# Rounded weights clipped by one Sign pass on ScalarE instead of a lift and a clip

## The chip, the cores and the metric

The kernel runs on one core of a Trainium2 chip. A core has TensorE (PE in the rows) for matrix products, VectorE (DVE), ScalarE (ACT) and GpSimd (POOL) for work on elements, and SyncE (SP), which here issues the transfers. Each engine has its own instruction queue and works through it strictly in the order in which the program was written; they meet only at semaphores. The metric is the device time of one execution in microseconds, lower is better.

## The reference

```python
def bit_linear(x, w, b):
    gamma_x = jnp.clip(jnp.max(jnp.abs(x), axis=-1, keepdims=True), 1e-05, None)
    scale_x = 127.0 / gamma_x
    x_dq = jnp.clip(jnp.round(x * scale_x), -128.0, 127.0) / scale_x
    ...
    gamma_w = jnp.clip(jnp.mean(jnp.abs(w)), 1e-05, None)
    w_dq = jnp.clip(jnp.round(w / gamma_w), -1.0, 1.0) * gamma_w
    ...
    return jnp.einsum('bsd,hd->bsh', x_ste, w_ste) + b
...
x = x + _L0_xattn_ref(_layernorm(x, axis=-1), L0_xattn_k, fside_S2_0, ctx_2048, ctx_2048, 8)
# _L0_ffn_ref: gate = silu(bit_linear(x, gate)); val = bit_linear(x, val); bit_linear(gate * val, out)
x = x + _L0_ffn_ref(_layernorm(x, axis=-1), ...)
```

`x` has the shape 16 x 128 x 256. The first half is a causal convolution of the products of channels (done with Toeplitz matrices), the second a gated network of 256 to 1024 to 256 whose three weight matrices are reduced to -1, 0 and 1 times one scale each (`w_dq`). The change touches only how `jnp.clip(jnp.round(w / gamma_w), -1, 1)` is formed.

## The kernel before, in words

The work is cut into 16 tiles of 128 rows by 256 columns. Per tile t: layer norm (`normalise1`, ACT), a transpose on PE and its copy back (`evacuate_vT`, ACT), all products of pairs (`pairs`, line 239, POOL, 128x1024 twice), the convolution (`conv`, six float32 products of 128x512 on PE), the products with the context (`product`, DVE, four times), a first addition (`fold`, line 267, POOL), the rest of the sum on PE (`mix`), the residual (`residual`, DVE), the second layer norm (`centre2`, `square2` on ACT, `rstd2_of` on POOL), quantising (`quantise_x`, ACT), its transpose (`transpose_xq`, PE), the gate and value products (`gate_val`, PE, on banks that ACT has filled with the bias in `seed_gate` and `seed_val`), `silu` (ACT), `hidden` and `max_hidden` (DVE), `quantise_hidden` and `row_integers` (ACT), a transpose by DMA (`transpose_rows`), and the output product (`project`, PE). The tiles are pipelined several deep. No scheduler decides anything: each engine's order is a list written out by hand, the tiles interleaved, and every hand-over has a semaphore of its own.

The weights are prepared once, between the first tiles. For each of the three matrices GATE, VAL, OUT (128x2048 in float32): the sum of absolute values, the scale, then `round_weights` on ACT (line 542), which multiplies by the inverse scale and adds `ROUND` = 3 x 2^22 so that the float32 addition rounds to an integer. What follows depends on the matrix. For GATE and VAL, `lift_weights` on ACT (line 550) takes Relu(w - ROUND + 1) into bfloat16. For OUT, `lift_weights` on DVE (line 936) does the same with an addition and a maximum. For all three, `clip_weights` on DVE (line 941) then takes min(w, 2) - 1 in place in bfloat16. The first `gate_val` waits for `w_ready` of GATE and VAL, the first `project` for that of OUT.

In ACT's list `lift_weights(GATE)` follows `round_weights(GATE)` and `lift_weights(VAL)` stands before `quantise_x(0)`; `round_weights(OUT)` stands before `silu(1, 0)`. In DVE's list the clips of GATE and VAL stand around `residual(1)`, `lift_weights(OUT)` behind `residual(3)` and `clip_weights(OUT)` behind `hidden(2, 1)`.

Of the kernel before, what the change touches and what calls it, by code (L numbers as in the profile page):

```python
# [8 lines left out]
P = 128  # L9
# [10 lines left out]
ROUND = float(3 << 22)  # L20
# [4 lines left out]
GATE, VAL, OUT = range(3)  # L25
# [7 lines left out]
def build(nc, x_d, ct_d, toep_d, skip_d, gw_d, vw_d, ow_d, bias_d, ob_d, ident_d, out_d):  # L33
    f32, bf16, i16 = mybir.dt.float32, mybir.dt.bfloat16, mybir.dt.int16
    ALU, ACT, AX = mybir.AluOpType, mybir.ActivationFunctionType, mybir.AxisListType
    ctx = ExitStack()
    with ctx:  # L37
        def sb(name, shape, dt=f32):
            return ctx.enter_context(nc.sbuf_tensor(name, shape, dt))

        def sem(name):
            return ctx.enter_context(nc.semaphore(name))

        def sems(name, n):
            return [sem(f"{name}{k}") for k in range(n)]
# [10 lines left out]
        ident16 = sb("ident16", [P, P], bf16)  # L56
        ones = sb("ones", [P, P])
        minus_half = sb("minus_half", [P, 2])
        lift = sb("lift", [P, 1])
        ob = sb("ob", [P, L])  # L60
        bias_rep = sb("bias_rep", [P, 2 * HIDDEN])
        w_raw = sb("w_raw", [P, 3, 2 * HIDDEN])
        w_abs = sb("w_abs", [P, 2 * HIDDEN], bf16)
        w_t = sb("w_t", [P, 3, 2 * HIDDEN], bf16)
# [60 lines left out]
        def val_bank(t, half):  # L125
            return {(LAST - 1, 1): y_late[0], (LAST, 0): mix_bank}.get((t, half), v_bank)
# [23 lines left out]
        step_gam_ready = sem("step_gam_ready")  # L150
        seed_gam_ready = sem("seed_gam_ready")
        rounded = sems("rounded", 3)
        lifted = sems("lifted", 3)
        w_ready = sems("w_ready", 3)
        bias_ready = sems("bias_ready", 2)
        stats_ready = sem("stats_ready")
# [50 lines left out]
        def wait(eng, s, n):  # L207

            if n > 0:
                eng.wait_ge(s, n)  # L210
# [44 lines left out]
        def wait_rows_free(eng, t):  # L255

            if t - 2 >= BY_DMA:
                eng.wait_ge(hqT_in_psum, t - 1 - BY_DMA)
            else:
                wait(eng, hqi_ready, t - 1)  # L260
# [109 lines left out]
        @block.gpsimd  # L370
        def _(pool):
            pool.memset(minus_half[:, :], -0.5)
            pool.memset(lift[:, :], 1.0 - ROUND)
            pool.memset(x2c[:, :, L:], L * (L * LN_EPS) ** 0.5)
            pool.memset(ones[:, :], 1.0).then_inc(setup_ready, 1)
            pool.wait_ge(setup_ready, 1)
# [153 lines left out]
        def _(act):  # L530
# [9 lines left out]
            def round_weights(n):  # L540
                act.wait_ge(inv_gam_ready, n + 1)
                act.activation(w_raw[:, n, :], w_raw[:, n, :], ACT.Copy, bias=ROUND,
                               scale=inv_gam[:, n:n + 1]).then_inc(rounded[n], 1)

            def lift_weights(n):

                act.wait_ge(rounded[n], 1)
                if n == 0:
                    act.wait_ge(setup_ready, 1)
                act.activation(w_t[:, n, :], w_raw[:, n, :], ACT.Relu, bias=lift[:, :])\  # L550
                   .then_inc(lifted[n], 1)

            def scale_bias(n):
                act.wait_ge(bias_in, 16)
                act.wait_ge(seed_gam_ready, n + 1)
                cols = slice(n * HIDDEN, (n + 1) * HIDDEN)
                act.activation(bias_rep[:, cols], bias_rep[:, cols], ACT.Copy,
                               scale=seed_gam[:, n:n + 1]).then_inc(bias_ready[n], 1)
# [5 lines left out]
            def normalise1(t):  # L564
                act.wait_ge(shift1_ready, t + 1)
                wait(act, vT_in_psum, t - 1)
                act.activation(v[:, t % 2, :], row(x_all, t), ACT.Identity, scale=rstd1_at(t),
                               bias=shift1[:, t % 2, :]).then_inc(v_ready, 1)

            def evacuate_vT(t):  # L570
                act.wait_ge(vT_in_psum, t + 1)
                if t >= 2:
                    wait_pairs(act, t - 2, 0)
                    wait_pairs(act, t - 2, 1)
                act.activation(vT[:, t % 2, :], z_bank[:, 0:L], ACT.Copy).then_inc(vT_ready, 1)  # L575
# [23 lines left out]
            def quantise_x(t):  # L599
                act.wait_ge(quant_x_ready, t + 1)  # L600
                wait(act, xqT_in_psum, t - 1)
                act.activation(xq[:, t % 2, :], x2c[:, t % 2, 0:L], ACT.Copy, bias=ROUND_BITS,
                               scale=quant_x[:, t % 2, :]).then_inc(xq_ready, 1)
# [7 lines left out]
            def seed_gate(t, half):  # L611

                bank_ = gate_bank(t, half)
                if t == 0 and half == 0:
                    act.wait_ge(bias_ready[GATE], 1)
                    act.wait_ge(banks_open, 1)
                if bank_ is y_late[2]:
                    act.wait_ge(prod_done[2], TILES)
                elif bank_ is y_late[1]:
                    act.wait_ge(prod_done[1], TILES)  # L620
                elif t == LAST:
                    act.wait_ge(silu_done[0], LAST)
                elif half:
                    act.wait_ge(silu_done[0], t + 1)
                else:
                    wait(act, silu_done[1], t)
                act.wait_ge(inv_ready, t + 1)
                act.activation(bank_[:, :], bias_rep[:, columns_of(half)], ACT.Copy,  # L628
                               scale=inv_x[:, t % 2, :]).then_inc(gate_seeded[half], 1)

            def seed_val(t, half):
                bank_ = val_bank(t, half)
                if t == 0 and half == 0:
                    act.wait_ge(bias_ready[VAL], 1)
                    act.wait_ge(banks_open, 1)
                if bank_ is y_late[0]:
                    act.wait_ge(prod_done[3], TILES)
                elif bank_ is mix_bank:
                    act.wait_ge(x2_ready, TILES)
                elif t == LAST:  # L640
                    act.wait_ge(hid_done[0], LAST)
                elif half:
                    act.wait_ge(hid_done[0], t + 1)
                else:
                    wait(act, hid_done[1], t)
                act.wait_ge(inv_ready, t + 1)
                first = HIDDEN + half * UNIT
                act.activation(bank_[:, :], bias_rep[:, first:first + UNIT], ACT.Copy,  # L648
                               scale=inv_x[:, t % 2, :]).then_inc(val_seeded[half], 1)
# [8 lines left out]
            def quantise_hidden(t):  # L658
                act.wait_ge(quant_h_ready, t + 1)
                wait_rows_free(act, t)  # L660
                act.activation(hq[:, t % 2, :], hid[:, t % 2, :], ACT.Copy, bias=ROUND_BITS,  # L661
                               scale=quant_h[:, :]).then_inc(hq_ready, 1)
# [31 lines left out]
            normalise1(2)  # L694
            evacuate_vT(2)
            round_weights(GATE)
            lift_weights(GATE)
            normalise1(3)
            round_weights(VAL)
            centre2(0)  # L700
            square2(0)
            abs_sum(OUT)
            scale_bias(GATE)
            lift_weights(VAL)
            quantise_x(0)
            evacuate_vT(3)
            seed_gate(0, 0)
# [20 lines left out]
            silu(1, 0)  # L728
            seed_gate(1, 1)
            seed_val(1, 1)  # L730
            quantise_hidden(0)
            evacuate_vT(5)
            silu(1, 1)
# [174 lines left out]
        def _(dve):  # L908
# [21 lines left out]
                dve.tensor_scalar(seed_gam[:, col], inv_gam[:, col], QMAX, None,  # L930
                                  ALU.mult).then_inc(seed_gam_ready, 1)

            def lift_weights(n):

                dve.wait_ge(rounded[n], 1)
                dve.tensor_scalar(w_t[:, n, :], w_raw[:, n, :], 1.0 - ROUND, 0.0,  # L936
                                  ALU.add, ALU.max).then_inc(lifted[n], 1)

            def clip_weights(n):
                dve.wait_ge(lifted[n], 1)  # L940
                dve.tensor_scalar(w_t[:, n, :], w_t[:, n, :], 2.0, 1.0, ALU.min,
                                  ALU.subtract).then_inc(w_ready[n], 1)

            def product(t, unit):
                half, part = unit // 2, unit % 2
                dve.wait_ge(y_ready[unit], t + 1)
                wait(dve, sum4_done[half], t)
                c = ct_all[:, t * L + half * P:t * L + (half + 1) * P]\
                    .rearrange("p (b i) -> p i b", i=NH)
                dve.tensor_tensor(  # L950
                    prod[:, unit * UNIT:(unit + 1) * UNIT]
                    .rearrange("p (i b j) -> p i b j", j=NH, b=B),
                    y_bank[(4 * t + unit) % 3][:, :].rearrange("p (i b j) -> p i b j", j=NH, b=B),
                    c[:, part * NH // 2:(part + 1) * NH // 2, :].unsqueeze(3)
                    .broadcast_to([P, NH // 2, B, NH]),
                    ALU.mult).then_inc(prod_done[unit], 1)
# [179 lines left out]
            range_of_x(0)  # L1136
            invert_x(0)
            quant_of_x(0)
            clip_weights(GATE)
            add_epsilon(5)  # L1140
            residual(1)
            shift1_of(4)
            clip_weights(VAL)
            stats_of(6)
            moments_of(6)
            product(2, 2)
# [36 lines left out]
            hidden(1, 1)  # L1183
            max_hidden(1)
            residual(3)
            lift_weights(OUT)
            moments_of(8)
            sum_skipped(4)
            max_x(3)
# [12 lines left out]
            quant_of_hidden(1)  # L1202
            product(5, 0)
            hidden(2, 1)
            clip_weights(OUT)
            max_hidden(2)
            stats_of(9)
            product(5, 1)
# [593 lines left out]
```

## Time and profile before

| what | value |
|---|---|
| median of 3 runs (lowest, highest) | 177.0 us (176.27, 179.31) |
| the profiled execution: its time, its span | 176.27 us, 174.5 us |
| PE busy | 161.8 us (93%), 765 products |
| ACT busy | 148.0 us (85%), 266 instructions |
| DVE busy | 147.6 us (85%), 407 instructions |
| POOL busy | 141.8 us (81%), 122 instructions |
| DMA | 16.20 MB, mean 93 GB/s |

The profile is of one execution. The span goes from the first to the last instruction of the core; 1.8 us of the execution's own time lie around it. Busy time is what instructions of an engine took; PE's ends are modelled, so a busy PE is not a PE at its peak. The granted clock of PE was full in every slice. A line such as L941 names the line of the kernel printed above.

### The profile page before, as it was taken

How to read it: one execution, taken by the hardware profiler on the slowest of the kernel's cores; microseconds unless marked ns; L12 is line 12 of the kernel's file. 1: busy time of each engine (PE TensorE's matmuls, PEld its weight loads, DVE VectorE, ACT ScalarE, POOL GpSimd, SP SyncE). 2: the span in 40 equal slices, each digit the busy share in tenths (PEclk: the TensorE clock that was granted, in tenths of full speed). 3: DMA queues.
4: the chain of work that ended last, by engine and by line, in shares of the span. 5: the costliest groups of instructions: out<-in, count | busy, mean ns of one | idle time of the engine just before them, and what ended most of it. 6: DMA issues, size and time to landing. Idle time of an engine off the chain costs nothing.

```text
span 174.5 us, 3262 instructions
## 1 busy us (share of the span) xinstructions
PE 161.8 (93%) x765; PEld 93.2 (53%) x765; DVE 147.6 (85%) x407; ACT 148.0 (85%) x266; POOL 141.8 (81%) x122
## 2 busy tenths in 40 slices
PE   7999899799898999999999999999999999997672
PEld 7954444453444546464646464655556554664251
DVE  1499979789999989898999988989897899897883
ACT  2306999989989989898989898998989897999961
POOL 1257999999999999999999998999999989052400
PEclk9999999999999999999999999999999999999999
DMA  5899930401009310706043312121202003200102
GB/s 159 289 326 390 398 122 4 150 2 32 0 0 207 69 60 1 214 26 124 4 120 120 75 47 60 64 62 62 60 32 49 15 30 90 60 32 32 34 0 92
DMA packets 20611, 16.20 MB, mean 93 GB/s; under 512 B 13552, under 2 KB 18032, under 8 KB 20080
## 3 DMA queue, kind: packets, MB, share of 16 engines
q1 hardware_dynamic: 20592, 16.00, 30.3%
q8 instruction: 6, 0.10, 0.2%
q14 instruction: 13, 0.11, 0.2%
HBM read 10.75 MB, written 2.10 MB: 74 GB/s over the span
## 4 chain that ended last, share of the span: by engine, by line
POOL 44%; issue 20%; DVE 4%; POOLq 1%; PE 1%; ACT 1%; DVEq 0%
POOL kv L239 22%; POOL sum L267 9%; POOL skipped L411 5%; POOL x_all L420 4%; POOL rstd L398 3%; DVE hid L1034 1%; DVE hmax L1042 1%; POOLq L37 1%; POOLq L210 1%; POOL hq L438 1%; PE y_b L1624 1%; ACT hq L679 0%; ACT hqT L685 0%; DVE w_t L936 0%; DVE res L1076 0%
## 5 line engine op out<-in xcount | busy, mean ns | idle before, releaser
L239 POOL TENSOR_TENSOR kv<-vT,ct_all 128x1024 f32<-128x1024 f32 x29 | 64.7, 2237 | 3.6 <-ACT vT L575 3.4
L267 POOL TENSOR_TENSOR sum<-prod 128x512 f32<-128x512 f32 x30 | 38.6, 1291 | 0.1
L655 ACT ACTIVATE silu_g<-g_bank,scales 128x512 f32<-128x512 f32 x30 | 20.5, 683 | 3.7 <-PE v_bank L1588 2.8
L1034 DVE TENSOR_TENSOR hid<-v_bank,silu_g 128x512 f32<-128x512 f32 x30 | 20.5, 683 | 3.3 <-ACT silu_g L655 2.7
L1523 PE MATMUL y_a<-kv,toep 128*128 128x512 f32 x44 | 22.7, 597 | 0.0
L1523 PE MATMUL y_b<-kv,toep 128*128 128x512 f32 x42 | 21.7, 598 | 0.0
L1523 PE MATMUL y_c<-kv,toep 128*128 128x512 f32 x42 | 21.6, 595 | 0.0
L648 ACT ACTIVATE v_bank<-bias_rep,inv_x 128x512 f32<-128x512 f32 x30 | 20.4, 680 | 0.5 <-DVE hid L1034 0.3
L628 ACT ACTIVATE g_bank<-bias_rep,inv_x 128x512 f32<-128x512 f32 x30 | 20.4, 682 | 0.4
L1042 DVE TENSOR_REDUCE hmax<-hid 128x1 f32<-128x1024 f32 x16 | 19.4, 1212 | 0.2
L398 POOL TENSOR_TENSOR rstd<-var,minus_half 128x2 f32<-128x2 f32 (+1 forms) x16 | 10.7, 669 | 10.4 <-ACT squares L588 10.3
L1588 PE MATMUL g_bank<-w_t,xqT 128*128 128x512 bf16 x60 | 17.8, 379 | 1.1 <-ACT xqT L608 1.1
L1588 PE MATMUL v_bank<-w_t,xqT 128*128 128x512 bf16 x60 | 17.9, 379 | 0.0
L1537 PE MATMUL mix_bank<-ident,sum 128*128 128x128 f32 x120 | 17.3, 273 | 0.0
L950 DVE TENSOR_TENSOR prod<-y_b,ct_all 128x512 f32<-128x512 f32 x21 | 14.3, 682 | 1.8 <-PE y_b L1523 1.7
L950 DVE TENSOR_TENSOR prod<-y_a,ct_all 128x512 f32<-128x512 f32 x22 | 14.9, 679 | 0.9 <-PE y_a L1523 0.9
L1624 PE MATMUL o_bank<-w_t,hqT 128*128 128x256 bf16 x112 | 14.5, 273 | 0.4 <-ACT hqT L673 0.3
L1537 PEld LDWEIGHTS mix_bank<-ident,sum 128*128 128x128 f32 x120 | 14.1, 141 | 1.5 <-issue 0.8
L661 ACT ACTIVATE hq<-hid,quant_h 128x1024 f32<-128x1024 f32 x13 | 14.8, 1137 | 0.0
L411 POOL TENSOR_TENSOR skipped<-kv,skip_rep 128x256 f32<-128x256 f32 x16 | 14.1, 881 | 0.7 <-DMA skip_rep<-in_skip 0.7
L1624 PEld LDWEIGHTS o_bank<-w_t,hqT 128*128 128x128 bf16 x112 | 10.7, 98 | 7.1 <-issue 5.4
L950 DVE TENSOR_TENSOR prod<-y_c,ct_all 128x512 f32<-128x512 f32 x21 | 14.3, 681 | 0.1
(125 smaller groups left out, 337.8 us busy)
## 6 DMA issues: line engine op xcount, KB each, us to landing
x_all<-in_x SPq DMA_DIRECT2D x8, 256.0 KB, 3.2
ct_all<-in_ct SPq DMA_DIRECT2D x8, 256.0 KB, 3.7
toep<-in_toep SPq DMA_DIRECT2D x16, 128.0 KB, 2.1
out<-res SPq DMA_DIRECT2D x16, 128.0 KB, 1.8
w_raw<-in_gw SPq DMA_DIRECT2D x1, 1024.0 KB, 7.3
w_raw<-in_vw SPq DMA_DIRECT2D x1, 1024.0 KB, 10.2
bias_rep<-in_bias SPq DMA_DIRECT2D x1, 1024.0 KB, 10.9
w_raw<-in_ow SPq DMA_DIRECT2D x1, 1024.0 KB, 12.5
```

The costliest lines, as they stand in the source:

```text
L239: eng.tensor_tensor(o.rearrange("p (i b j) -> p i b j", i=NH, j=NH), vT[:, t % 2, half * P:(half + 1) * P].rearrange("p (b i) -> p i b", i=NH)
L267: eng.tensor_tensor(sum4[:, t % 2, columns_of(half)], src[:, 0:UNIT], src[:, UNIT:], ALU.add).then_inc(sum4_done[half], 1)
L411: pool.tensor_tensor(skipped[:, t % 2, :, :, :], own, skip_rep[:, t * NH:(t + 1) * NH].unsqueeze(1).unsqueeze(1) .broadcast_to([P, HALVES, ...
L628: act.activation(bank_[:, :], bias_rep[:, columns_of(half)], ACT.Copy, scale=inv_x[:, t % 2, :]).then_inc(gate_seeded[half], 1)
L655: act.activation(silu_g[:, columns_of(half)], gate_bank(t, half)[:, :], ACT.Silu, scale=scales[:, t % 2, 0:1]).then_inc(silu_done[half], 1)
L950: dve.tensor_tensor(prod[:, unit * UNIT:(unit + 1) * UNIT] .rearrange("p (i b j) -> p i b j", j=NH, b=B), y_bank[(4 * t + unit) % 3][:, :] ...
L1034: dve.tensor_tensor(hid[:, t % 2, columns_of(half)], val_bank(t, half)[:, :], silu_g[:, columns_of(half)], ALU.mult)\
L1042: dve.tensor_reduce(hmax[:, :], hid[:, t % 2, :], AX.X, ALU.max, apply_absolute_value=True).then_inc(hmax_ready, 1)
L1523: pe.matmul(bank_[:, :], toep[:, t % TOEPS, 0:P], k[:, half, cols], start=(half == 0), stop=True).then_inc(y_ready[unit], 1)
L1537: mm = pe.matmul(mix_bank[:, cols], sum4[:, t % 2, first:first + P], ident[:, :], is_transpose=True, start=False, stop=(i == NH // 2 - 1))
L1588: mm = pe.matmul(bank_[:, :], xqT[:, t % 2, c * P:(c + 1) * P], w_t[:, n, first:first + UNIT], start=False, stop=(c == HALVES - 1), skip_g ...
L1624: mm = pe.matmul(out_bank(t)[:, 0:L], hqT[:, t % 2, c * P:(c + 1) * P], w_t[:, OUT, c * L:(c + 1) * L], start=(c == 0), stop=(c == HCH - 1))
```

## The change

The rounded weights w are integers plus ROUND. Before, they were clipped in two steps (add 1 and take the maximum with 0; take the minimum with 2 and subtract 1). The change computes sign(w - ROUND) in one ACT instruction for each of the three matrices, with the constant -ROUND in a column of its own (`minus_round`, in place of `lift`). For an integer, its sign is the same as its clip to -1 and 1. The DVE functions `lift_weights` and `clip_weights`, their four calls and the semaphores `lifted` are gone; for OUT a call of the new ACT function is added before `quantise_hidden(0)`.

```diff
@@ def _(act):
-            def lift_weights(n):
+            def clip_weights(n):
                 act.wait_ge(rounded[n], 1)
                 if n == 0:
                     act.wait_ge(setup_ready, 1)
-                act.activation(w_t[:, n, :], w_raw[:, n, :], ACT.Relu, bias=lift[:, :])\
-                   .then_inc(lifted[n], 1)
+                act.activation(w_t[:, n, :], w_raw[:, n, :], ACT.Sign, bias=minus_round[:, :])\
+                   .then_inc(w_ready[n], 1)
@@
             round_weights(GATE)
-            lift_weights(GATE)
+            clip_weights(GATE)
@@
             scale_bias(GATE)
-            lift_weights(VAL)
+            clip_weights(VAL)
             quantise_x(0)
@@
             seed_gate(1, 1)
             seed_val(1, 1)
+            clip_weights(OUT)
             quantise_hidden(0)
             evacuate_vT(5)
@@ def _(dve):
-            def lift_weights(n):
-                dve.wait_ge(rounded[n], 1)
-                dve.tensor_scalar(w_t[:, n, :], w_raw[:, n, :], 1.0 - ROUND, 0.0,
-                                  ALU.add, ALU.max).then_inc(lifted[n], 1)
-            def clip_weights(n):
-                dve.wait_ge(lifted[n], 1)
-                dve.tensor_scalar(w_t[:, n, :], w_t[:, n, :], 2.0, 1.0, ALU.min,
-                                  ALU.subtract).then_inc(w_ready[n], 1)
@@
             quant_of_x(0)
-            clip_weights(GATE)
             add_epsilon(5)
             residual(1)
             shift1_of(4)
-            clip_weights(VAL)
@@
             residual(3)
-            lift_weights(OUT)
             moments_of(8)
@@
             hidden(2, 1)
-            clip_weights(OUT)
             max_hidden(2)
```

On ACT the list grows by one instruction, between the seed of the value bank for the second half of tile 1 and the quantising of tile 0's hidden row (vT, silu_g and scales behind it are `evacuate_vT(5)`, `silu(1, 1)` and `dequant_scales(2)`). Before:

```order
L655 ACTIVATE silu_g<-g_bank,scales 128x512
L628 ACTIVATE g_bank<-bias_rep,inv_x 128x512
L648 ACTIVATE v_bank<-bias_rep,inv_x 128x512
L661 ACTIVATE hq<-hid,quant_h 128x1024
L575 ACTIVATE vT<-z_bank 128x256
```

Now:

```order
L654 ACTIVATE silu_g<-g_bank,scales 128x512
L627 ACTIVATE g_bank<-bias_rep,inv_x 128x512
L647 ACTIVATE v_bank<-bias_rep,inv_x 128x512
L549 ACTIVATE w_t<-w_raw,minus_round 128x2048
L660 ACTIVATE hq<-hid,quant_h 128x1024
L574 ACTIVATE vT<-z_bank 128x256
```

Everything of ACT from `hq` on stands one place later. On DVE, at the same place in the program (behind the maximum of tile 1's hidden row), the 128x2048 instruction is gone. Before:

```order
L1042 TENSOR_REDUCE hmax<-hid 128x1
L1001 SCALAR_TENSOR_TENSOR x2,total2<-mix_bank,x_all 128x256
L936 TENSOR_SCALAR w_t<-w_raw 128x2048
L967 BN_AGGR moments<-stats 128x2
L986 TENSOR_REDUCE mix_bank<-skipped 128x32
```

Now:

```order
L1031 TENSOR_REDUCE hmax<-hid 128x1
L990 SCALAR_TENSOR_TENSOR x2,total2<-mix_bank,x_all 128x256
L956 BN_AGGR moments<-stats 128x2
L975 TENSOR_REDUCE mix_bank<-skipped 128x32
```

The start of ACT's list, with its one load of an activation table, reads the same but for line numbers. Now:

```order
L528 UNCONDITIONAL_BRANCH
L530 ACT_TABLE_LOAD
L566 ACTIVATE v<-x_all,shift1,first_rstd 128x256
```

No other ACT_TABLE_LOAD stands in the list of either program. The other three DVE instructions removed are the in-place clips; PE, POOL and SP keep their lists.

## Rows read from the trace of the kernel before

**Rows 1.** By stretch: us, busy of PE, PEld, DVE, ACT, POOL; clock, DMA share, GB/s.

```profile
44.00:58.00 14.00, 12.23 (x59) 6.49 (x58) 13.82 (x34) 13.28 (x26) 14.00 (x11) 1.00 0.30 66
58.00:157.00 99.00, 99.00 (x457) 56.07 (x455) 88.07 (x248) 90.53 (x171) 91.17 (x75) 1.00 0.25 65
```

**Rows 2.** Part 4 of the page, the chain that ended last, by engine.

```profile
POOL 44%; issue 20%; DVE 4%; POOLq 1%; PE 1%; ACT 1%; DVEq 0%
```

**Rows 3.** Timeline of PE, 60 to 175 us: start, us, engine, line, idle before.

```profile
65.70 0.59 PE L1588 MATMUL g_bank<-w_t,xqT 128*128 128x512 bf16 x2
...
74.93 0.59 PE L1588 MATMUL g_bank<-w_t,xqT 128*128 128x512 bf16 x2
...
121.08 0.59 PE L1588 MATMUL g_bank<-w_t,xqT 128*128 128x512 bf16 x2
...
158.56 0.61 PE L1595 MATMUL o_bank<-ident,hq 128*128 128x128 bf16 x8 [1.02 <-DVE res L1076]
```

**Rows 4.** Timeline of PE, 30 to 60 us.

```profile
32.09 0.61 PE L1588 MATMUL g_bank<-w_t,xqT 128*128 128x512 bf16 x2 [1.08 <-ACT xqT L608]
...
46.36 0.33 PE L1533 MATMUL mix_bank<-ident,term 128*128 128x128 f32 x1 [0.82 <-POOL sum L267]
...
46.96 0.28 PE L1572 MATMUL z_bank<-ident,xq 128*128 128x128 bf16 x2
...
55.17 0.29 PE L1572 MATMUL z_bank<-ident,xq 128*128 128x128 bf16 x2 [0.78 <-ACT xq L602]
...
57.54 1.03 PE L1624 MATMUL o_bank<-w_t,hqT 128*128 128x256 bf16 x8
```

**Rows 5.** Timeline of ACT, 16 to 62 us.

```profile
19.26 2.00 ACT L550 ACTIVATE w_t<-w_raw,lift 128x2048 bf16<-128x2048 f32 x1
21.17 0.59 ACT L567 ACTIVATE v<-x_all,shift,first_rstd 128x256 f32<-128x256 f32 x1
...
44.27 1.14 ACT L661 ACTIVATE hq<-hid,quant_h 128x1024 f32<-128x1024 f32 x1
...
46.33 0.50 ACT L602 ACTIVATE xq<-x2c,quant_x 128x256 f32<-128x256 f32 x1
...
51.66 0.69 ACT L648 ACTIVATE v_bank<-bias_rep,inv_x 128x512 f32<-128x512 f32 x1 [0.34 <-DVE hid L1034]
...
52.55 1.05 ACT L667 ACTIVATE hqi<-hq 128x1024 bf16<-128x1024 int16 x1
...
54.42 0.30 ACT L596 ACTIVATE scales<-step_gam,range_x 128x2 f32<-128x2 f32 x1 [0.17 <-DVE quant_h L1060]
```

**Rows 6.** Groups of instructions with their shapes: busy us, mean ns, idle before.

```profile
L550 ACT ACTIVATE w_t<-w_raw,lift 128x2048 bf16<-128x2048 f32 x2 | 4.0, 1994 | 0.0
L941 DVE TENSOR_SCALAR w_t<-w_t 128x2048 bf16<-128x2048 bf16 x3 | 2.9, 953 | 0.0
L936 DVE TENSOR_SCALAR w_t<-w_raw 128x2048 bf16<-128x2048 f32 x1 | 1.7, 1687 | 0.0
```

**Rows 7.** Timeline of DVE, 46 to 57 us.

```profile
46.38 0.67 DVE L1034 TENSOR_TENSOR hid<-v_bank,silu_g 128x512 f32<-128x512 f32 x1
...
48.62 1.69 DVE L936 TENSOR_SCALAR w_t<-w_raw 128x2048 bf16<-128x2048 f32 x1
...
50.95 0.68 DVE L1034 TENSOR_TENSOR hid<-v_bank,silu_g 128x512 f32<-128x512 f32 x1
...
55.52 1.17 DVE L941 TENSOR_SCALAR w_t<-w_t 128x2048 bf16<-128x2048 bf16 x1
```

**Rows 8.** Timeline of POOL, 46 to 62 us.

```profile
49.16 3.16 POOL L239 TENSOR_TENSOR kv<-vT,ct_all 128x1024 f32<-128x1024 f32 x1
...
56.09 2.61 POOL L239 TENSOR_TENSOR kv<-vT,ct_all 128x1024 f32<-128x1024 f32 x1
...
59.48 2.15 POOL L239 TENSOR_TENSOR kv<-vT,ct_all 128x1024 f32<-128x1024 f32 x1
```

**Rows 9.** The instructions of line 531: duration ns min/median/max, first and last start.

```profile
L531 ACT ACT_TABLE_LOAD  x1: 1283/1283/1283, 0.7 to 0.7; - x1
```

More of the change, by code:

```diff
@@ L58, in build @@
         minus_half = sb("minus_half", [P, 2])
-        lift = sb("lift", [P, 1])
+        minus_round = sb("minus_round", [P, 1])
         ob = sb("ob", [P, L])
@@ L152, in build @@
         rounded = sems("rounded", 3)
-        lifted = sems("lifted", 3)
         w_ready = sems("w_ready", 3)
@@ L372, in _ @@
             pool.memset(minus_half[:, :], -0.5)
-            pool.memset(lift[:, :], 1.0 - ROUND)
+            pool.memset(minus_round[:, :], -ROUND)
             pool.memset(x2c[:, :, L:], L * (L * LN_EPS) ** 0.5)
```

## The prediction, made blind

> **What bounds the kernel now.** I read busy time by stretch first. From 58 to 157 us PE is busy for 99.00 of 99.00 us, with 457 products; ACT has 90.53, DVE 88.07, POOL 91.17 [rows 1]. A modelled busy time can hide small gaps, so PE's timeline has to confirm it. There the gate product of tile 3, the next one and the one five tiles on start at 65.70, 74.93 and 121.08 us [rows 3]: 9.23 us for the first tile and (121.08 - 74.93) / 5 = 9.23 for the others. A queue that waited for anybody would not be that regular. The first idle time that the timeline names after the first output product (57.54 us [rows 4]) is the 1.02 us before the product at 158.56 [rows 3]. So for about 100 us PE does nothing but its own work and cannot catch up: **whatever delays PE before 57.5 us arrives at the end whole, and what is won there too**, so long as the other engines keep PE's pace. The chain of waits gives POOL 44% and PE 1% [rows 2]. Since POOL is nearly full as well and takes its work from banks that PE fills, the chain can run through either; the constant 9.23 us decides for PE.
>
> That leaves the stretch from 16 to 58 us, in which the change lies. In 44 to 58 us POOL is busy for 14.00 of 14, DVE for 13.82, ACT for 13.28 and PE for 12.23 [rows 1]. PE's idle time there is 0.82 us for a POOL sum (until 46.36), 0.78 us for ACT's `xq` (until 55.17), and a little before the first output product at 57.54 [rows 4].
>
> **GATE and VAL.** Relu becomes Sign on the same 128x2048 operand with the same form of bias: the row gives 1.994 us for Relu [rows 6], and I take the same for Sign, difference 0. DVE loses two clips of 953 ns on average, 1.9 us together [rows 6]. The first gate product was not waiting for them: it sat 1.08 us until ACT's `xqT` at 32.09 [rows 4]. ACT sets the pace of this stage and its list is unchanged, so the free DVE time becomes idle time: 0. Bounds: nothing lost, as nothing is added; 0.3 us won at most, if a product handed over earlier shortens a PE wait.
>
> **OUT, what DVE loses.** One lift, 1.69 us at 48.62, and one clip, 1.17 us at 55.52 [rows 7]. Neither is waited for by PE: the next row of DVE for ACT's sake is `hid` at 50.95, for which ACT had sat idle for 0.34 us until 51.66 [rows 5, 7].
>
> **OUT, what ACT gains.** One 128x2048 pass in front of `hq` at 44.27. A pass of this kind took 2.00 us at 19.26 and the next instruction started at 21.17 [rows 5], so the queue moves back by 1.91 us. Its input was rounded several instructions earlier, so it does not wait. Behind it stand, in order, `hq`, `vT`, `silu(1, 1)`, `scales`, `xq` of tile 2, and all later work of ACT.
> - `xq` of tile 2 moves from 46.33-46.83 to 48.24-48.74. PE's next instruction after `mix(3)` is its transpose, at 46.96 [rows 4], only 0.13 us after the old `xq`. It now starts at about 48.78: **PE is 1.8 us late**. The convolution and gate products behind it start 1.8 us late too.
> - DVE waits as well: `hid` of tile 1 moves from 46.38 to 48.2 (it needs `silu(1, 1)`). The vanished lift gives this back: before, DVE was past the lift at 50.23; now it passes that place at 50.5. Its next product for ACT, `hid` of tile 2, then waits for a silu that is itself 1.8 us late, and starts at about 52.45 instead of 50.95, 1.5 us late.
> - ACT's next seed waited 0.34 us for that `hid`; now it starts when `hid` ends, at 53.16 instead of 51.66 [rows 5]: ACT's lateness falls to 1.5 us here. The 0.17 us before `scales` at 54.42 is such a wait on DVE too, and DVE is 1.5 us late there.
> - `xq` of tile 3 and its transpose move from 55.17 to 56.7. PE, 1.8 us late, would be ready at 56.2, so its old gap of 0.78 shrinks to 0.5: PE is 1.5 us late.
> - `hqi` moves from 52.55 to 54.05, its DMA transpose with it, and the first output product from 57.54 [rows 4] to about 59.0: 1.5 us. After that PE never waits.
> - POOL starts its pairs of tile 5 later, since `vT` comes 1.9 us late, but works without being held up (below), and is level again by 58.7.
>
> How sure are the 1.5 us? From below, ACT's idle times in this stretch (0.34 and 0.17) and PE's spare 0.13, 0.78 and 0.28, if they all counted, would leave 1.91 - 0.51 - 0.28 = 1.1. From above it is the whole 1.9. I take **1.5**, as each step above gives it.
>
> One behaviour speaks for a gain. The POOL pairs that ran beside the lift took 3.16 us, those beside the clip 2.61, and undisturbed ones 2.15 [rows 8]: 1.0 and 0.5 us of POOL go back with the DVE instructions. The Trainium skill, page "SBUF — State Buffer", section "Who interferes with whom", says that a DVE tensor_scalar in a two-port mode holds the port pair of GpSimd, whose instruction then waits; by that rule 1.5 us come back on POOL, and the trace agrees. In the sum it counts as nothing, because POOL's relief meets an idle POOL: its pairs now wait 1.4 us for `vT`. If POOL set the end, the sum would be 1.5 us less than before.
>
> **Sum.** 176.27 + 0 + 1.5 = 177.8 us against the profiled execution, whose 176.27 us is the lowest of the three runs shown; their median is 177.0, on which the same sum gives 178.5. I forecast between them: **178.0**.
>
> **Rivals.**
> 1. *Hidden* (chance 0.13). ACT's extra 1.9 us is absorbed since DVE and POOL are freed: 176.3 to 177.0. For it: ACT is only 85% busy and DVE gives back 2.9 us. Against it: PE's transpose starts 0.13 us after `xq`, and nothing of DVE's relief lies before `xq`.
> 2. *POOL is the bound, faster* (0.06). The chain of waits gives it 44% [rows 2], and its pairs get 1.0 + 0.5 us back [rows 8]: 176.27 - 1.5 = 174.8. Against it are the constant 9.23 us.
> 3. *The delay grows, slower* (0.07). PE, ACT and DVE hand work to each other in a ring (`xq`, transpose, `xqT`, gate product, silu, `hid`). ACT is busy 90.53 of 99 us [rows 1], so it has 0.8 us a tile to regain its place. If the later transposes are reached late by ACT in each of two tiles, another 1 to 2 us goes: 179.3 to 180.3. It decides if PE idles again after the first output product, where it now has no gap.
> 4. *Table loads, slower* (0.03). If Sign is not in the table that Silu uses, ACT loads it before GATE's pass, goes back before the first silu, and again both for OUT: four loads at 1.283 us [rows 9] are 5.1, on an ACT that paces PE: 176.3 + 1.5 + 5.1 = 182.9. The changed list of ACT has one load, as before, which speaks against it. The Trainium skill, page "ScalarE: Activation LUTs", section "Table sets: the hidden batching unit", says that cheap functions such as relu, copy, identity and abs are in every set, and does not name sign there; the same page's 2.66 us for a switch would make it 10.6 us. No row here tells of Sign.
>
> **How the numbers follow.** The forecast with its bounds (1.1 to 1.9 on 176.3 to 177.0, so 177.4 to 178.9) has 0.71. The range of 176.3 to 179.8 takes in rival 1 and half of rival 3, and leaves out some 0.15 with scatter between runs. A measurement of this kernel tells about 2% from no change, which is 173.5 to 180.5. Faster by over 2% needs more than rival 2 gives: 0.02. Slower takes rival 4, the far end of rival 3 and scatter: 0.07. Within: 0.91.
>
> **What would show it.** In the changed profile: one Sign of 1.99 us near 44.3; the transpose of `xq` of tile 2 at 48.8, with about 1.8 us of idle PE before it that names ACT's `xq`; the first output product at 59.0; tiles still 9.23 us apart; POOL pairs of 2.15 us throughout; DVE busy for 4.5 us less, ACT for 2.0 more. I am wrong if the first output product is not late (rival 1), if it is late but the end is not (the bound is not PE), or if PE has gaps after 60 us (rival 3).

## The result, and the profile after

| | before | changed kernel |
|---|---|---|
| median of 12 runs each | 176.97 us | 179.38 us |
| lowest, highest | 176.27, 179.66 | 178.19, 182.05 |
| profiled execution, its span | 176.27, 174.5 us | 179.71, 177.9 us |

The ratio is 1.0146, with a 95% interval of 1.01 to 1.0193: slower, by less than 2%. The comparison leaves out one run of the changed kernel, at 182.05 us, and the five runs of the kernel before that took 179.07 us or more, so it sets both groups of the changed kernel, described next, against the shorter group of the kernel before alone.

The 12 runs of the changed kernel fall into two groups: six from 178.19 to 179.04 us, at a mean granted clock of 1.0, and six from 179.71 us up, at 0.99 or 0.987. Those of the kernel before fall into seven from 176.27 to 177.0 and five from 179.07 to 179.66. The profiled execution of the changed kernel is of its upper group, and the one before of its lower: their difference is 3.4 us, while the two lower groups (medians 178.4 and 176.7) are 1.7 apart. The experiments look for the cause of each upper group.

Busy time of the changed kernel, from part 1 of its page:

```profile
PE 162.6 (91%) x765; PEld 92.9 (52%) x765; DVE 144.0 (81%) x403; ACT 150.1 (84%) x267; POOL 140.0 (79%) x122
```

DVE has 3.6 us less than before, ACT 2.1 more, POOL 1.8 less. The 5.4 us less of busy time on DVE and POOL have not made the kernel shorter. The groups by line, with their shapes:

```profile
L549 ACT ACTIVATE w_t<-w_raw,minus_round 128x2048 bf16<-128x2048 f32 x3 | 6.0, 1993 | 0.0
L238 POOL TENSOR_TENSOR kv<-vT,ct_all 128x1024 f32<-128x1024 f32 x29 | 63.0, 2179 | 5.4 <-ACT vT L574 5.2 <-issue 0.2
```

Sign costs 1993 ns against the 1994 of Relu [rows 6]. POOL's pairs wait for ACT's `vT`.

The timeline of PE after, where [rows 4] were taken before (start, us; idle before and what ended it in brackets):

```profile
48.94 0.40 PE L1557 MATMUL z_bank<-ident,xq 128*128 128x128 bf16 x2 [1.67 <-ACT xq L601]
49.13 2.02 PE L1506 MATMUL y_a<-kv,toep 128*128 128x512 f32 x2
50.94 1.44 PE L1508 MATMUL y_a<-kv,toep 128*128 128x512 f32 x2
52.22 0.59 PE L1573 MATMUL g_bank<-w_t,xqT 128*128 128x512 bf16 x2
...
58.26 0.28 PE L1557 MATMUL z_bank<-ident,xq 128*128 128x128 bf16 x2 [0.50 <-ACT xq L601]
...
60.94 1.03 PE L1609 MATMUL o_bank<-w_t,hqT 128*128 128x256 bf16 x8 [0.42 <-DMA hqT<-hqi]
...
69.08 0.59 PE L1573 MATMUL g_bank<-w_t,xqT 128*128 128x512 bf16 x2
...
78.31 0.59 PE L1573 MATMUL g_bank<-w_t,xqT 128*128 128x512 bf16 x2
```

The transpose of tile 2's `xq` starts at 48.94 instead of 46.96, after 1.67 us of idle PE. Of the 1.98 us, 0.15 are an offset that the two executions had before 28 us, so 1.83 belong to the change. The two float32 pairs behind it take 2.02 and 1.44 us. In the kernel before they took 1.08 and 1.02:

```profile
47.07 1.08 PE L1521 MATMUL y_a<-kv,toep 128*128 128x512 f32 x2
47.99 1.02 PE L1523 MATMUL y_a<-kv,toep 128*128 128x512 f32 x2
```

The first output product starts at 60.94 instead of 57.54, 3.4 us late, and from there the tiles are 9.23 us apart again (78.31 - 69.08), as in [rows 3]; the span is 3.4 us longer. Why the products are slower stands in the stretches of that time (columns as in [rows 1], the granted clock last but two):

```profile
48.00:49.00 1.00, 0.06 (x1) 0.06 (x2) 0.67 (x1) 1.00 (x4) 1.00 (x1) 0.68 0.00 0
49.00:50.00 1.00, 1.00 (x3) 0.57 (x4) 0.91 (x2) 1.00 (x3) 1.00 (x2) 0.50 0.00 0
50.00:51.00 1.00, 1.00 (x3) 0.39 (x2) 0.97 (x5) 1.00 (x3) 1.00 (x2) 0.50 0.00 0
51.00:52.00 1.00, 1.00 (x3) 0.38 (x2) 0.64 (x2) 0.78 (x3) 1.00 (x1) 0.61 0.00 0
52.00:53.00 1.00, 1.00 (x5) 0.43 (x4) 0.00 (x0) 0.00 (x0) 1.00 (x2) 1.00 0.00 0
```

PE was idle, and its clock fell to 0.50, which is its level of 1.2 GHz, while it was idle; it stayed there for 2.8 us of the following work and was back at 1.00 (2.4 GHz) by 52. Half of that time is lost, and the two pairs show it: (2.02 - 1.08) + (1.44 - 1.02) = 1.4 us.

The same stall on ACT's timeline: the new pass, and what stands behind it.

```profile
44.43 1.99 ACT L549 ACTIVATE w_t<-w_raw,minus_round 128x2048 bf16<-128x2048 f32 x1
46.33 1.14 ACT L660 ACTIVATE hq<-hid,quant_h 128x1024 f32<-128x1024 f32 x1
48.38 0.50 ACT L601 ACTIVATE xq<-x2c,quant_x 128x256 f32<-128x256 f32 x1
```

`hq` starts 2.06 us and `xq` 2.05 us later than in [rows 5]; less the offset, 1.9. For `xq` of tile 3, ACT no longer waits for DVE, as it did in [rows 5], but for PE's value product:

```profile
56.94 0.69 ACT L654 ACTIVATE silu_g<-g_bank,scales 128x512 f32<-128x512 f32 x1 [0.28 <-PE v_bank L1573]
```

### The profile page after: what moved, and what is told of

Same layout as the page of the kernel before. It is cut to its first block, busy times and chain, and to the rows that moved or that the text cites. A ratio compares the mean times of both kernels' runs of the same rounds, so it can differ in the third digit from the quotient of the medians.

```text
span 177.9 us, 3259 instructions
## 1 busy us (share of the span) xinstructions
PE 162.6 (91%) x765; PEld 92.9 (52%) x765; DVE 144.0 (81%) x403; ACT 150.1 (84%) x267; POOL 140.0 (79%) x122
## 4 chain that ended last, share of the span: by engine, by line
POOL 42%; issue 25%; ACT 12%; DVE 7%; PE 6%; DMA 4%; POOLq 1%; SPq 1%; DVEq 0%; ACTq 0%
POOL kv L238 23%; POOL sum L266 8%; POOL skipped L410 5%; DMA w_raw<-in_gw 4%; POOL x_all L419 4%; ACT w_raw L541 3%; POOL rstd L397 2%; PE y_a L1506 2%; DVE hid L1023 2%; ACT silu_g L654 1%; PE y_a L1508 1%; ACT w_abs L536 1%; ACT xq L601 1%; ACT g_bank L627 1%; DVE hmax L1031 1%
## 5 line engine op out<-in xcount | busy, mean ns | idle before, releaser
L238 POOL TENSOR_TENSOR kv<-vT,ct_all 128x1024 f32<-128x1024 f32 x29 | 63.0, 2179 | 5.4 <-ACT vT L574 5.2
L266 POOL TENSOR_TENSOR sum<-prod 128x512 f32<-128x512 f32 x30 | 38.1, 1275 | 1.5 <-DVE prod L939 1.3
```

The source lines that it names most:

```text
L238: eng.tensor_tensor(o.rearrange("p (i b j) -> p i b j", i=NH, j=NH), vT[:, t % 2, half * P:(half + 1) * P].rearrange("p (b i) -> p i b", i=NH)
L266: eng.tensor_tensor(sum4[:, t % 2, columns_of(half)], src[:, 0:UNIT], src[:, UNIT:], ALU.add).then_inc(sum4_done[half], 1)
```

## The experiments

**Theory.** Only the pass for OUT costs: it delays ACT's queue, and PE with it, before PE's closed chain begins. When PE is idle for that long its clock may fall, which adds about 1.4 us. **Rivals:** the passes for GATE and VAL cost something too; the upper group has another cause than PE's idle time; the relief of DVE and POOL is worth something that OUT's pass hides.

### One part at a time

*Only GATE and VAL by Sign; OUT keeps its lift and clip on DVE.*

```diff
-            lift_weights(GATE)
+            clip_weights(GATE)      # ACT, Sign; the same for VAL
-            clip_weights(GATE)      # DVE; the same for VAL
```

> Sign on ScalarE for GATE and VAL alone; OUT is lifted and clipped on VectorE as before. Theory (only the pass for OUT costs, because it stands in ScalarE's queue ahead of the transpose of xq of tile 2): as before, ratio 1.000 within 0.003, PE's transpose of xq of tile 2 again at about 47.0 us. Rival (the two freed VectorE clips, or Sign itself, move something on the path): 0.5 us or more away from before, in either direction; Sign over 1.99 us would show it at once.

Measured: five runs from 176.4 to 177.2 and seven from 179.4 to 180.07 us; ratio 1.001 (0.9992 to 1.0028), which is that of the short runs. The part for GATE and VAL costs and brings nothing.

*Only OUT by Sign.*

```diff
             seed_val(1, 1)
+            clip_weights(OUT)       # ACT, Sign
             quantise_hidden(0)
...
-            lift_weights(OUT)       # DVE
...
-            clip_weights(OUT)       # DVE
```

> Relu and VectorE's clip for GATE and VAL as before; OUT by one Sign on ScalarE at the place of the change. Theory: all of the change's cost, 1.7 to 2.4 us more than before (ratio 1.010 to 1.015), the transpose of xq of tile 2 at about 48.8 us. Rival (the parts for GATE and VAL carry a share): less than 1.2 us.

Measured: 178.45 us median of 7, five of them from 177.72 to 178.71 at clock 1.0, two at 180.59 and 181.49 with 0.99 and 0.987; ratio 1.0079 (1.0051 to 1.0108). The ratio is of the five lower runs alone and lies under the expected 1.010 to 1.015; their median of 178.3 is that of the lower group of the changed kernel (178.4). So all of the cost is that of OUT, and the two groups come with it. The profiled execution is of the upper group. Its transpose waits as long as in the changed kernel, but here the clock is still full while PE is idle and falls only when PE has begun to work again:

```profile
49.42 0.29 PE L1579 MATMUL z_bank<-ident,xq 128*128 128x128 bf16 x2 [1.66 <-ACT xq L610]
```

```profile
48.00:49.00 1.00, 0.00 (x0) 0.00 (x0) 0.18 (x1) 1.00 (x4) 0.72 (x1) 1.00 0.00 0
49.00:50.00 1.00, 0.58 (x3) 0.52 (x4) 0.91 (x2) 1.00 (x3) 1.00 (x1) 0.80 0.00 0
```

The two pairs behind it take 1.96 and 1.87 us, so that here the clock takes (1.96 - 1.08) + (1.87 - 1.02) = 1.7 us.

### Is the upper group the clock?

*PE kept busy.* Seven float32 products of ones, into a bank that nobody reads then, stand before the transpose that waits.

```diff
+            def fill_stall(n):
+                pe.wait_ge(prod_done[3], 4)
+                for _ in range(n):
+                    pe.matmul(y_bank[0][:, 0:P], ones[:, :], ones[:, :], start=True, stop=True)
@@
             mix(3)
+            fill_stall(7)
             transpose_xq(2, 6)
```

> The changed kernel with 7 float32 128x128 products of ones (results unused, into the bank that the next convolution overwrites) put on PE ahead of the transpose of xq of tile 2, where it sat idle for 1.67 us. Theory (the profiled run lost a further 1.4 us because the granted clock fell to half after that idle time): the transpose is as late as in the changed kernel, but the clock stays full from 48 to 52 us and the convolution product behind it takes 1.1 us and not 2.0; the runs of about 180.3 us go, those of about 178.4 stay, so the median falls by 0.5 to 1 us against the changed kernel. Rival (the clock falls for another reason, for instance by time of the run): half of the runs still near 180.3, and the clock in the profile as low as before.

Measured: 178.8 us median of 6 (178.64 to 179.61), ratio 1.0119 (1.0096 to 1.0143). No run reached 180, and the mean clock was at least 0.997 in all. PE's timeline:

```profile
47.13 1.73 PE L1471 MATMUL y_a<-ones 128*128 128x128 f32 x14
...
49.05 1.08 PE L1511 MATMUL y_a<-kv,toep 128*128 128x512 f32 x2
49.97 1.02 PE L1513 MATMUL y_a<-kv,toep 128*128 128x512 f32 x2
...
59.92 1.03 PE L1614 MATMUL o_bank<-w_t,hqT 128*128 128x256 bf16 x8 [0.80 <-DMA hqT<-hqi]
```

The fill covers the stall, and the pairs behind it take 1.08 and 1.02 us: the 1.4 us are gone. They are not all won in this execution, because the output product now waits 0.80 us for the transpose by DMA, which took 4.5 us from issue to landing here, against 3.8 before.

*The pass twice.*

```diff
             seed_val(1, 1)
+            act.wait_ge(rounded[OUT], 1)
+            act.activation(w_t[:, OUT, :], w_raw[:, OUT, :], ACT.Sign, bias=minus_round[:, :])\
+               .then_inc(first_pass, 1)
+            act.wait_ge(first_pass, 1)
             clip_weights(OUT)
```

> The changed kernel with the Sign for OUT done twice in a row. Theory (PE has no spare time after 47 us, so every us of ScalarE's queue there reaches the end): a further 1.9 us on the changed kernel (ratio to before about 1.021 to 1.026), PE idle for about 3.6 us ahead of the transpose of xq of tile 2. Rival (the queue has slack that the first pass used up or that the second still finds): under 1 us more.

Measured: 182.71 us median of 6 (182.09 to 186.81), ratio 1.0337 (1.0292 to 1.0381), none with a clock over 0.991. The expected further 1.9 us was missed: against the lower group of the changed kernel (178.4) the second pass of 2 us cost 4.3, against its median of 179.38 it cost 3.3. The waiting transpose and the first output product on PE:

```profile
51.21 0.39 PE L1562 MATMUL z_bank<-ident,xq 128*128 128x128 bf16 x2 [3.70 <-ACT xq L602]
...
65.20 1.03 PE L1614 MATMUL o_bank<-w_t,hqT 128*128 128x256 bf16 x8 [1.79 <-DMA hqT<-hqi]
```

And the clock there:

```profile
49.00:51.00 2.00, 0.00 (x0) 0.00 (x0) 0.40 (x1) 2.00 (x5) 0.93 (x1) 0.50 0.00 0
51.00:53.00 2.00, 1.79 (x4) 0.97 (x5) 1.91 (x5) 2.00 (x5) 2.00 (x3) 0.50 0.00 0
53.00:55.00 2.00, 2.00 (x4) 0.57 (x3) 0.88 (x3) 1.05 (x4) 2.00 (x2) 0.50 0.00 0
55.00:57.00 2.00, 2.00 (x8) 0.99 (x7) 0.10 (x1) 0.79 (x2) 2.00 (x3) 0.92 0.00 0
```

After 3.70 us of idle time the clock is at 0.50 for the whole of 49 to 55 us in this execution, and the mean clock is 0.991 or less in each of the six runs. After 1.67 us the mean clock was 0.99 or less in 6 of 12 runs of the changed kernel (2 of 7 with OUT alone), with the fill in none of 6. So the fall follows PE's idle time, and becomes more frequent as that grows. The clock is not the whole of the extra time here: the transpose by DMA took 5.5 us from issue to landing in this execution, against 4.1 in the changed kernel, and the output product waits 1.79 us for it instead of 0.42. The Trainium skill, page "TensorE: Matmul & The Clock Gate", section "The HAM clock gate", says that a PE without enough work is set to half its clock and back again once it is busy; the stretches above agree, with 0.50 and the return to 1.00.

### What is the relief of DVE and POOL worth?

*OUT is neither rounded nor clipped:* ACT writes it scaled into bfloat16 in the place of `round_weights(OUT)`, so the weights of the output product are not those of the reference. ACT's list keeps its length, and DVE loses the lift and the clip.

```diff
-            round_weights(OUT)
+            act.wait_ge(inv_gam_ready, OUT + 1)
+            act.activation(w_t[:, OUT, :], w_raw[:, OUT, :], ACT.Copy,
+                           scale=inv_gam[:, OUT:OUT + 1]).then_inc(w_ready[OUT], 1)
...
-            lift_weights(OUT)
...
-            clip_weights(OUT)
```

> The kernel before without the lift and the clip of OUT on VectorE and with nothing in their place: ScalarE's rounding pass scales OUT straight into bfloat16, so the OUT weights are neither rounded nor clipped. It shows what VectorE's and GpSimd's relief are worth alone. Theory: 0 to 0.5 us less than the fastest runs of before (ScalarE's waits of 0.34 and 0.17 us on VectorE go), no runs near 179.5. Rival (GpSimd's 1.5 us of holding up are on the path, as its 44% in the chain of waits suggests): 1.5 us less or more than that.

Measured: 176.79 us median of 6 (176.42 to 178.18), ratio 1.0009 (0.9963 to 1.0055). PE's waits on its timeline:

```profile
54.81 0.29 PE L1572 MATMUL z_bank<-ident,xq 128*128 128x128 bf16 x2 [0.50 <-ACT xq L602]
...
57.75 1.03 PE L1624 MATMUL o_bank<-w_t,hqT 128*128 128x256 bf16 x8 [0.68 <-DMA hqT<-hqi]
```

The gap at `xq` of tile 3 shrinks from 0.78 to 0.50, but the output product waits for the transpose by DMA instead, and starts at 57.75, not earlier than the 57.54 of [rows 4]. Relief alone is worth nothing at the end. The gap of 0.50 is the same here, where PE has not stalled before, as in the changed kernel after its stall of 1.67 us and with the pass twice after its 3.70.

### Another place for the pass

*The Sign for OUT stands ahead of `quantise_hidden(1)`*, one tile later.

```diff
-            clip_weights(OUT)
             quantise_hidden(0)
...
             seed_val(3, 0)
+            clip_weights(OUT)
             quantise_hidden(1)
```

> The changed kernel with the Sign for OUT moved in ScalarE's list from ahead of quantise_hidden(0) to ahead of quantise_hidden(1), about 12 us later. Theory: the pass costs 1.0 to 1.6 us there (the first output product waits for it about 1 us, the next gate bank about 0.5 more), in waits of PE that are each too short for the clock to fall, so it lies at 177.7 to 178.4 without runs above 179.5. Rival (ScalarE has room for the pass later on): within 0.5 us of before.

Measured: 178.13 us median of 6 (177.82 to 178.44), ratio 1.0075 (1.004 to 1.0109). PE's waits:

```profile
58.64 1.05 PE L1609 MATMUL o_bank<-w_t,hqT 128*128 128x256 bf16 x8 [1.14 <-ACT w_t L549]
...
61.83 0.44 PE L1488 MATMUL z_bank<-ident,v 128*128 128x128 f32 x2 [0.42 <-ACT v L566]
```

The stall is split in two of 1.14 and 0.42 us, the upper group is gone (none of 6), and most of the cost of the lower group stays: 1.3 us by the ratio, against 1.7.

### The upper group of the kernel before

The profiled execution of the first experiment (GATE and VAL only) fell in its upper group, and OUT's path in it is that of the kernel before. DVE and POOL there:

```profile
48.91 3.82 DVE L936 TENSOR_SCALAR w_t<-w_raw 128x2048 bf16<-128x2048 f32 x1
```

```profile
49.45 2.16 POOL L239 TENSOR_TENSOR kv<-vT,ct_all 128x1024 f32<-128x1024 f32 x1
51.55 1.73 POOL L398 TENSOR_TENSOR rstd<-var,minus_half 128x2 f32<-128x2 f32 x1
```

In [rows 7, 8] the lift took 1.69 and the pairs beside it 3.16 us; here the pairs take 2.16 and the lift 3.82. The recorded starts do not show who came first: the lift's stands 0.54 us ahead of that of the pairs in both executions. But when the lift starts, POOL is still at the instruction ahead of the pairs, `skipped` (before, then here):

```profile
48.35 0.88 POOL L411 TENSOR_TENSOR skipped<-kv,skip_rep 128x256 f32<-128x256 f32 x1
```

```profile
48.64 0.87 POOL L411 TENSOR_TENSOR skipped<-kv,skip_rep 128x256 f32<-128x256 f32 x1
```

Before, the lift ends 1.08 us after the end of `skipped` (50.31 and 49.23), here 1.12 us after the end of the pairs (52.73 and 51.61). An estimate from these ends: the lift needs 1.1 us for itself, stands still for the 0.6 us until `skipped` is done, and then either goes ahead of the pairs or stands still for all of them too. Here PE then waits, 1.45 us for a bank that ACT fills late and 1.12 for `xq` of tile 3:

```profile
54.83 0.60 PE L1586 MATMUL v_bank<-w_t,xqT 128*128 128x512 bf16 x2 [1.45 <-ACT v_bank L648]
...
57.41 0.29 PE L1570 MATMUL z_bank<-ident,xq 128*128 128x128 bf16 x2 [1.12 <-ACT xq L602]
...
60.12 1.05 PE L1622 MATMUL o_bank<-w_t,hqT 128*128 128x256 bf16 x8 [0.46 <-DVE w_t L941]
```

The output product comes 2.6 us later than in [rows 4], and the span is 3.3 longer. Of the 0.7 us between the two, 0.5 are one more wait of PE for ACT, whose own list had waited 0.91 us for DVE's residual before:

```profile
65.33 0.59 PE L1586 MATMUL g_bank<-w_t,xqT 128*128 128x512 bf16 x2 [0.51 <-ACT g_bank L628]
```

So one of DVE and POOL holds the other up, and which it is seems open from run to run. To test that, POOL is made to come second, first beside the lift:

```diff
             skip_pairs(4)
+            pool.wait_ge(lifted[OUT], 1)
             pairs(5, 1)
```

> The kernel before with one wait more: GpSimd starts pairs(5, 1) only when VectorE's lift of OUT is done. In the profiled execution of before the lift took 1.69 us and these pairs 3.16; in the one of e1_gate_val_only the pairs of 2.16 us came first and the lift took 3.82. Theory (the two engines exclude each other there, and who comes first decides between runs of about 176.7 and about 179.5 us): the runs near 179.5 disappear or become rare, the lift takes 1.7 us in the profile, and the fastest stay at 176.3 to 176.9. Rival (the runs near 179.5 have another cause): 4 in 10 of the runs still lie there.

Measured: 176.86 us median of 6 (176.71 to 177.35), ratio 1.0007 (0.9973 to 1.0042). Then beside the clip as well:

```diff
             add_out_bias(2)
+            pool.wait_ge(w_ready[OUT], 1)
             pairs(6, 0)
```

> e5_pairs_after_lift with a second wait: pairs(6, 0) start only when VectorE's clip of OUT is done (it took 1.17 us in the profile of before, 2.38 in that of e1_gate_val_only). Theory: as e5_pairs_after_lift, within 0.3 us, since the clip is off the path in either order unless the first output product waits for it. Rival (the clip's order decides too): fewer runs near 179.5 than in e5_pairs_after_lift.

Measured: 176.83 us median of 6 (176.49 to 177.04), ratio 1.0 (0.9966 to 1.0035). The upper group is gone with the first wait, and the second adds nothing. In the first of the two, the lift and the pairs take 1.68 and 2.15 us, one behind the other:

```profile
49.02 1.68 DVE L937 TENSOR_SCALAR w_t<-w_raw 128x2048 bf16<-128x2048 f32 x1
```

```profile
50.78 2.15 POOL L239 TENSOR_TENSOR kv<-vT,ct_all 128x1024 f32<-128x1024 f32 x1 [1.16 <-DVE w_t L937]
```

The wait of 1.16 us on POOL costs nothing: without it, the same pairs took 3.16 us.

### The parts that pay, together

*Sign for GATE and VAL, OUT on DVE, POOL's pairs behind the lift* (the first experiment and the fifth together).

> Sign on ScalarE for GATE and VAL, OUT on VectorE as before (e1_gate_val_only), with GpSimd's wait for the lift of OUT ahead of pairs(5, 1) (e5_pairs_after_lift). Theory: nothing of the change's cost and none of the runs near 179.5: all runs between 176.4 and 177.4, median 176.8. Rival (the freed VectorE time or the added wait costs something): median over 177.3.

Measured: 12 runs from 176.42 to 177.56 us, median and mean 176.95; ratio 1.0019 (0.9993 to 1.0045) against the short runs of the kernel before. In this batch the kernel before had 5 of 23 runs from 176.49 to 177.24 and 18 from 179.16 to 180.01, a median of 179.29 and a mean of 178.89. So this version is level with its better runs and has none of the others; in the four kernels with this wait that is so for all 36 runs, the highest of which took 177.56. It has not been told from the kernel before with the wait alone (176.86), so the Sign passes add nothing to it.

*The transpose by DMA issued first.* With SP's two loads behind it, not ahead:

```diff
             load_toep(8)
+            transpose_rows(0)
             load_x(5)
             load_context(5)
-            transpose_rows(0)
```

On the version just described:

> e9_sign_gv_ordered, and SyncE issues the DMA transpose of tile 0's hidden row ahead of the loads of x and context for tiles 10 and 11, not behind them. Theory (the transpose took 3.8 us where it ran beside those loads and 2.8 elsewhere, and the first output product waits for it): the transpose lands about 1 us sooner, PE's 0.28 us of idle time ahead of the first output product goes, 0.2 to 0.3 us less than e9_sign_gv_ordered. Rival (another wait ends at the same time): within 0.1 us.

Measured: 176.95 us median of 12 (176.5 to 177.43), ratio 1.0006 (0.9982 to 1.003): nothing, where 0.2 to 0.3 us were expected. The transpose landed after 3.3 us instead of 3.8, but in neither of the two executions had the output product waited for it. On the changed kernel with the fill, where the output product waited 0.80 us for that transpose:

> e3_filled with the same order of SyncE. There the first output product waited 0.80 us for the DMA transpose. Theory: that wait goes, 0.5 to 0.8 us less than e3_filled, so about 178.1, which is the bare cost of ScalarE's pass without clock and without the transfer's delay. Rival: the first output product then waits for something else, within 0.2 us of e3_filled.

Measured: 178.06 us median of 6 (177.75 to 178.33), ratio 1.0077 (1.0047 to 1.0108). The first output product:

```profile
59.20 1.04 PE L1614 MATMUL o_bank<-w_t,hqT 128*128 128x256 bf16 x8
```

It starts without a wait, 0.72 us earlier than with the fill alone, and the median is 0.74 lower. Free of the clock and of the DMA, the pass for OUT costs 178.06 - 176.8 = about 1.3 us, where 176.8 stands for the lower group of the kernel before.

## Why the prediction was right, and what it missed

The forecast of 178.0 us missed the median of 179.38 by 1.4 us, within its range of 176.3 to 179.8. That the range held it was in part luck. The forecast with its own bounds reached only from 177.4 to 178.9, which holds five runs of the lower group but not the median. The room above was left for the rival *The delay grows*, which is not what happened, and the median lies between two groups of six runs each. The direction, the place of the stall and its size were foreseen, and what follows a stall was not. By steps:

- **PE's closed chain**: right. The constant 9.23 us did not decide it, as the prediction says: a queue that waits for the same thing in every tile would be as regular. The delays decide it. After the first output product the tiles keep 9.23 us, and in five executions with different delays (57.54, 59.20, 59.92, 60.94 and 65.20 us) that product and the end of the span moved together: spans of 174.5, 176.4, 176.8, 177.9 and 182.2, which leaves 116.9 to 117.2 us behind it each time. It is not closed at once in every version: with the Sign one tile later, and in the profiled execution with GATE and VAL alone, PE had one more wait (0.42 and 0.51 us) behind that product, and 117.9 and 117.7 us followed it.
- **GATE and VAL at 0**: right (ratio 1.001).
- **OUT's pass, PE 1.8 us late at tile 2**: right, 1.83, and the idle time before it names ACT's `xq`, as it should.
- **1.5 us late after tile 3**: right in size, and only in part as a mechanism. The gap shrank from 0.78 to 0.50 as forecast. But the forecast had ACT still behind DVE, and less late than PE. What is seen is that ACT waits 0.28 us for PE's value product instead, and that the gap is 0.50 whether PE has stalled for 0, 1.67 or 3.70 us before: what shortens it is the relief of DVE, and not PE's lateness. Without the two terms below, 1.3 us were measured against the 1.5 and inside the bounds of 1.1 to 1.9. (The lower bound takes off ACT's two waits and PE's spare 0.28 us, but not the 0.13 and 0.78 that it names beside them.)
- **The clock**: missed. The sum carried an idle time of 1.8 us on PE and priced only the time itself. That this is followed by work at 1.2 GHz, 1.4 us lost, in half of the runs, is most of the distance between the forecast and the upper group (median 180.3), and since half of 12 runs lie there, it lifts the median.
- **`hqi` and its transpose at the same lateness as PE**: missed by 0.3 us here and by 0.7 with the fill. Here the stall (1.83), the clock (1.4) and the smaller gap (-0.28) make 2.95 of the 3.25 us by which the output product is late without the offset; the wait for the DMA is the rest. I moved the transpose as a block, and its landing time of 3.8 us with it. It took 4.1 here and 4.4, 4.5 and 5.5 in others, behind the two loads of 256 KB that SP issues just ahead of it, and 2.8 and 3.3 in the two executions where it went ahead of them.
- **POOL's relief at 0**: right (1.0009 for relief alone). POOL was level by 60.1 us, not 58.7; nobody waited for it.
- **Busy time**: ACT +2.1 (forecast +2.0), DVE -3.6 (forecast -4.5). The removed instructions took 1.69 us and three of 0.95, which is 4.55. The durations of all of DVE's instructions add up to 171.4 us before and 167.1 after, 4.3 less, so the rest of the list took 0.2 us more. That busy time fell by only 3.6 us is a matter of counting: neighbouring instructions overlap in the trace by about 0.1 us, and busy time counts an overlap once. (The 1.9 us for the clips of GATE and VAL used a mean that takes in OUT's longer one; they took 0.79 and 0.90.)
- **Rivals.** *Hidden* is out (a lower group at 178.4), and so is *POOL is the bound* (1.0009 for relief alone). *The delay grows* described gaps after the output product, and there are none up to 157 us: its price of 179.3 to 180.3 was that of the upper group, but for another reason. *Table loads* is out: the page of the changed kernel has one.

```profile
L530 ACT ACT_TABLE_LOAD  x1: 1283/1283/1283, 0.7 to 0.7; - x1
```

What I took for scatter of the kernel before, three runs of 176.27, 177.0 and 179.31, was two forms of one kernel. Against its 35 long runs among 64 in the four batches, the change removes a loss of about 2.8 us and adds one of 1.7 or 3.4. By plain means, 179.51 against 177.82 in its own batch, the change costs 1.7 us, less than between the profiled executions; against the mean of 178.89 in the last batch, in which the kernel before had more long runs, it would be 0.6.

**What stays open.** What decides, from run to run, whether the clock falls after 1.67 us of idle time; what decides whether the lift or the pairs go first; why the transpose by DMA took as long as 5.5 us behind the same two loads; and the long form of the kernel before was profiled only in the kernel with Sign for GATE and VAL.

## What to carry to other kernels

What a pass costs on another engine is decided by what stands behind it in that engine's queue, and not by how busy the engine is on average: look for the consumer with the least slack (here 0.13 us). Putting the pass behind that consumer, one tile later, took away the upper group here but only 0.3 us of the lower, because the next consumers had little slack too. When a change makes PE wait, price the wait and then what its clock does after it, or give PE something to do meanwhile. Two groups of runs in a tuned kernel are worth a look before any of its instructions: here one semaphore wait, with no cost that the runs show, took away 2.8 us that more than half of the runs were losing.

## What the runs showed of the hardware

- **The clock falls after short idle times too.** With 1.67 us of idle PE the profiled execution had 2.8 us of work at 0.50, and 6 of 12 runs a mean clock that fits it; with 3.70 us all six runs had, with seven small products in place of the idle time none of 12 (the two kernels with the fill). The fall came during the idle time in one execution and after work had begun again in another (1.00 in 48 to 49 us, 0.80 in 49 to 50).
- **A 128x2048 tensor_scalar of DVE and a 128x1024 tensor_tensor of POOL exclude each other.** Lift and pairs took 1.69 and 3.16 us, or 3.82 and 2.16, or 1.68 and 2.15 when put in order. The Trainium skill, page "SBUF — State Buffer", section "Who interferes with whom", says that whichever of the two begins first holds the shared ports for its whole instruction and the other is blocked. The durations agree, with 3.16 and 3.82; who began first can't be read from the recorded starts, which are 0.54 us apart in the same order both times. New to me was what follows: when the end of one POOL instruction leaves a waiting DVE pass and the next POOL instruction ready at the same moment, the kernel has, by this reading, two run times.
- **A transpose by DMA is slowed by loads issued just ahead of it.** It took 3.8 to 5.5 us behind two loads of 256 KB, and 2.8 and 3.3 ahead of them.
